# Attention scores in two column tiles of 64 and 48 sources, with both heads of a unit in shared banks

## What was changed

Each score matmul, and each row mask, becomes two: one with sources 0 to 63 of the block, which writes PSUM partitions 0 to 63, and one with sources 64 to 111, which writes 64 to 111. The scores of both heads lie one behind the other and are cut into banks together, so that an image fills 136 banks where it filled 176. The y product is cut into 8 quarters in place of 4 halves, the norm of v is computed per block of rows and per pair of heads, and all loops over images are written out as straight code.

```diff
+        SIDES = ((0, 64), (64, BP))
         NORMS = NW * PIX
+        tall2 = sum(window_reach(S // WINDOWS[MASKED])) + RB
...
-        def at_slot(w, u):
-
-            return (0, width(0, u), 2 * HALF)[w]
+        def at_slot(w, u, e=0):
+
+            both = width(0, u) + width(1, u)
+            return (e * both, e * both + width(0, u), 4 * HALF + e * tall2 * S)[w]
...
-        in_unit = [pieces((width(0, u) + width(1, u)) // S) for u in range(NU)]
-        first_chunk = [2 * sum(map(len, in_unit[:u])) for u in range(NU + 1)]
+        in_unit = [pieces(2 * (width(0, u) + width(1, u)) // S) for u in range(NU)]
+        first_chunk = [sum(map(len, in_unit[:u])) for u in range(NU + 1)]
...
-        Y_AT = [17, 19, 21, 23]
-        QK_AT = list(range(36, 44))
-        V_AT = list(range(44, 44 + NB))
+        Y_AT = list(range(15, 23))
+        QK_AT = list(range(32, 40))
+        V_AT = list(range(40, 40 + NB))
         others = sorted(Y_AT + QK_AT + V_AT)
-        NQK, NY, PLACES = len(QK_AT), len(Y_AT), NCH + len(others)
-        assert PLACES % RING == 0
+        NQK, NY, USED = len(QK_AT), len(Y_AT), NCH + len(others)
+        PLACES = -(-USED // RING) * RING
+        QUARTER = PIX // 4
...
-        sm = sb("sm", [BP, SLOTS, 2, 2, 2 * HALF + tall2 * S], F16)
+        sm = sb("sm", [BP, SLOTS, 2, 2 * (2 * HALF + tall2 * S)], F16)
...
-            with sp.Fori(1, B - 1) as b:
+            for b in range(1, B - 1):
...
-            def lengths(b):
-
-                dve.wait_ge(k.s_vf, since(NB * (b + 1)))
-                for a, z, t in sq:
-                    dve.tensor_tensor(t[:, 0:(z - a) * C], flat[:, a * C:z * C], flat[:, a * C:z * C],
-                                      ALU.mult).then_inc(k.s_sq, 1)
-                for i, (a, z, t) in enumerate(sq):
-                    dve.wait_ge(k.s_sq, since(2 * b + i + 1))
-                    dve.tensor_reduce(norm[:, 0, a * HEADS:z * HEADS],
-                                      t[:, 0:(z - a) * C].rearrange("p (h d) -> p h d", d=HD), AX.X, ALU.add
-                                      ).then_inc(k.s_n2, 1)
-
-            def norm_v(b):
+            def squares(b, t):
+                dve.wait_ge(k.s_vf, since(NB * b + t + 1))
+                dve.tensor_tensor(sq[:, t % 4], vf[:, t, :], vf[:, t, :], ALU.mult).then_inc(k.s_sq, 1)
+
+            def length(b, t):
+
+                dve.wait_ge(k.s_sq, since(NB * b + t + 1))
+                dve.tensor_reduce(norm[:, 0, t * HEADS:(t + 1) * HEADS],
+                                  sq[:, t % 4].rearrange("p (h d) -> p h d", d=HD), AX.X, ALU.add
+                                  ).then_inc(k.s_n2, 1)
+
+            def one_over_length(b):
                 dve.wait_ge(k.s_n1, since(b + 1))
                 dve.tensor_scalar(norm[:, 1, :], norm[:, 1, :], 1e-12, None, ALU.max
                                   ).then_inc(k.s_rn, 1)
                 dve.wait_ge(k.s_rn, since(2 * b + 1))
                 dve.reciprocal(norm[:, 1, :], norm[:, 1, :]).then_inc(k.s_rn, 1)
+
+            def v_norm(b, p):
...
+                for e in range(2 * p, 2 * p + 2):
+                    one = norm[:, 1, :].rearrange("p (t h) -> p t h", h=HEADS)[:, :, e:e + 1]
+                    at = vf[:, :, e * HD:(e + 1) * HD]
+                    dve.tensor_tensor(at, at, one.broadcast_to([BP, NB, HD]), ALU.mult).then_inc(k.s_vn, 1)
...
-            def low(b, u, e):
+            def low(b, u):
                 for i, (a, z) in enumerate(chunks(u)):
-                    n = chunk_at(u, e, i)
+                    n = chunk_at(u, i)
                     dve.wait_ge(k.s_hi, since(NCH * b + n + 1))
-                    dve.scalar_tensor_tensor(sm[:, u % SLOTS, e, 1, a:z], ring[0:BP, place(n) % RING, 0:z - a],
-                                             0.0, sm[:, u % SLOTS, e, 0, a:z], ALU.max, ALU.subtract
+                    dve.scalar_tensor_tensor(sm[:, u % SLOTS, 1, a:z], ring[0:BP, place(n) % RING, 0:z - a],
+                                             0.0, sm[:, u % SLOTS, 0, a:z], ALU.max, ALU.subtract
                                              ).then_inc(k.s_lo, 1)
...
-                mt, a = j // 2, j % 2 * HALF
+                mt, a = j // 4, j % 4 * QUARTER
                 dve.wait_ge(k.s_res, since(b + 1))
                 dve.wait_ge(k.s_y, since(NY * b + j + 1))
-                dve.scalar_tensor_tensor(xb[:, 1, mt, a:a + HALF], ring[:, bank, 0:HALF], so[:, 0:1],
-                                         xb[:, 1, mt, a:a + HALF], ALU.mult, ALU.add).then_inc(k.s_ysum, 1)
+                dve.scalar_tensor_tensor(xb[:, 1, mt, a:a + QUARTER], ring[:, bank, 0:QUARTER], so[:, 0:1],
+                                         xb[:, 1, mt, a:a + QUARTER], ALU.mult, ALU.add).then_inc(k.s_ysum, 1)
...
-            def score(b, u, e, i):
+            def score(b, u, i):
+
 
                 p, h, t = units[u]
-                head, (a, z) = 2 * p + e, chunks(u)[i]
-                bank = ring[0:BP, place(chunk_at(u, e, i)) % RING]
+                a, z = chunks(u)[i]
+                bank = ring[0:BP, place(chunk_at(u, i)) % RING]
                 first = True
-                for w in PSUM_MASKED:
-                    at, row = at_slot(w, u), rows(w, h, t)[0]
-                    lo, hi = max(a, at), min(z, at + width(w, u))
-                    if lo < hi:
-                        of = row * S + lo - at
-                        mm = pe.matmul(bank[:, lo - a:hi - a], stacks[:, 0, head, t * BP:(t + 1) * BP],
-                                       stacks[:, 1 + w, head, of:of + hi - lo], start=first, stop=True,
-                                       skip_group_check=True)
-                        first = False
-                for w in PSUM_MASKED:
-                    at, row = at_slot(w, u), rows(w, h, t)[0]
-                    up, down = window_reach(S // WINDOWS[w])
-                    for side, edge in ((0, RB * t - down), (1, RB * t + up + 1)):
-                        lo = max(a, at, at + (edge - row) * S)
-                        hi = min(z, at + width(w, u), at + (edge + RB - 1 - row) * S)
+                for e in range(2):
+                    head = 2 * p + e
+                    for w in PSUM_MASKED:
+                        at, row = at_slot(w, u, e), rows(w, h, t)[0]
+                        lo, hi = max(a, at), min(z, at + width(w, u))
                         if lo < hi:
-                            of = lo - at + (row - edge) * S
-                            mm = pe.matmul(bank[:, lo - a:hi - a], rowa[:], rowb[:, side, of:of + hi - lo],
-                                           start=False, stop=True, skip_group_check=True)
+                            of = row * S + lo - at
+                            for c, d in SIDES:
+                                mm = pe.matmul(bank[c:d, lo - a:hi - a],
+                                               stacks[:, 0, head, t * BP + c:t * BP + d],
+                                               stacks[:, 1 + w, head, of:of + hi - lo], start=first, stop=True,
+                                               skip_group_check=True)
+                            first = False
+                for e in range(2):
+                    for w in PSUM_MASKED:
+                        at, row = at_slot(w, u, e), rows(w, h, t)[0]
+                        up, down = window_reach(S // WINDOWS[w])
+                        for side, edge in ((0, RB * t - down), (1, RB * t + up + 1)):
+                            lo = max(a, at, at + (edge - row) * S)
+                            hi = min(z, at + width(w, u), at + (edge + RB - 1 - row) * S)
+                            if lo < hi:
+                                of = lo - at + (row - edge) * S
+                                for c, d in SIDES:
+                                    mm = pe.matmul(bank[c:d, lo - a:hi - a], rowa[:, c:d],
+                                                   rowb[:, side, of:of + hi - lo], start=False, stop=True,
+                                                   skip_group_check=True)
                 mm.then_inc(k.s_s, 1)
...
-                                       sm[:, u % SLOTS, e, half, at:at + m], start=first and i == 0, stop=True,
+                                       sm[:, u % SLOTS, half, at:at + m], start=first and i == 0, stop=True,
...
-                mt, h = divmod(j, 2)
+                mt, c = divmod(j, 4)
                 pe.wait_ge(k.s_otlo, since(KT * (b + 1)))
                 for kt in range(KT):
-                    mm = three_passes(pe, ring[:, bank, 0:HALF],
+                    mm = three_passes(pe, ring[:, bank, 0:QUARTER],
                                       lambda a: wo[:, a, kt, mt * 128:(mt + 1) * 128],
-                                      lambda a: ot[:, kt, a, h * HALF:(h + 1) * HALF], kt == 0, kt == KT - 1)
+                                      lambda a: ot[:, kt, a, c * QUARTER:(c + 1) * QUARTER], kt == 0,
+                                      kt == KT - 1)
```

(126 more changed lines are left out.)

7 lines of the change are left out of this document (1 added, 6 removed).

## What the kernel has to compute

```python
q = sigmoid(einsum('bchw,oc->bohw', gn(x), Wq)); k = sigmoid(... Wk)
v = v / max(norm(v, axis=1), 1e-12)
Ik, Ikv = integral(k), integral(einsum('bfhw,bghw->bfghw', k, v))
for w in (1, 2, 4):                     # boxes of 28, 14 and 7 pixels
    wk, wkv = box(Ik, 28 // w), box(Ikv, 28 // w)
    attn = einsum('bdhw,bdfhw->bfhw', q, wkv)
    outs.append(attn / (einsum('bdhw,bdhw->bhw', q, wk) + 1e-6))
return x + einsum('bchw,oc->bohw', concatenate(outs), Wout) + bout
```

## Baseline

| what | value |
|---|---|
| time, median of 3 runs | 5011.43 us (5005.9 to 5011.64) |
| the profiled execution | 5012.68 us, span 5010.9 us |
| granted TensorE clock, 4200 to 4350 us | 0.92 |
| residual copy L2082, once per image | first start 3814.9 us, eighth 4907.7 us: 156.1 us per image |
| chain of waits in 4200 to 4350 us, share of "issue" | 15.8% |
| DVE waiting for ACT (L1908 for L2052) from 3850 us on | 228.6 us |
| PEld of L2156 waiting for DVE L1908 from 3850 us on | 119.2 us |

### Its profile

One profiled execution on the slowest core, in us unless ns is written; L12 is line 12 of the kernel. 1 busy time (PEld: TensorE's weight loads), 2 busy tenths in 40 slices (PEclk: granted clock), 3 DMA queues, 4 the chain that ended last, 5 costly groups with the idle time before them and its releaser, 6 DMA issues. The chain is left out here.

```text
span 5010.9 us, 105867 instructions
## 1 busy us (share of the span) xinstructions
PE 4530.9 (90%) x42616; PEld 3382.1 (67%) x42616; DVE 2637.4 (53%) x4107; ACT 2249.6 (45%) x4153; POOL 642.7 (13%) x756
## 2 busy tenths in 40 slices
PE   4499999999999767899999999999969988899887
PEld 2298898998998734566666666666746555555554
DVE  5644444444444267444444444344437767776674
ACT  4534334334334167333333333333327656666564
POOL 0000000000000000000000000000005445454454
PEclk9799999999999988899999999999979988998898
DMA  4322312312312152412212213122122232322331
GB/s 166 90 57 74 90 56 74 91 55 74 91 55 74 40 181 94 106 55 64 86 59 82 65 54 95 50 86 62 55 68 80 75 91 80 95 74 67 93 83 49
DMA packets 166275, 392.98 MB, mean 78 GB/s; under 512 B 39334, under 2 KB 108438, under 8 KB 161612
## 3 DMA queue, kind: packets, MB, share of 16 engines
q1 hardware_dynamic: 165804, 386.44, 25.8%
HBM read 300.32 MB, written 66.18 MB: 73 GB/s over the span
## 5 line engine op out<-in xcount | busy, mean ns | idle before, releaser
L140 PE MATMUL m_ps_y<-weights,m_hh 128*112 128x512 f16 (+1 forms) x6720 | 1356.3, 358 | 21.3 <-DVE m_hh L1404 21.3
L140 PE MATMUL l_ps_h<-l_xo,weights 128*128 128x224 f16 (+1 forms) x13824 | 1196.5, 246 | 0.6 <-ACT l_h L964 0.6
L140 PEld LDWEIGHTS l_ps_h<-l_xo,weights 128*128 128x128 f16 x13824 | 1162.9, 96 | 34.5 <-issue 0.9
L140 PEld LDWEIGHTS m_ps_y<-weights,m_hh 128*112 128x112 f16 x6720 | 838.9, 130 | 454.2 <-DVE m_hh L1404 24.4
L1908 DVE SCALAR_TENSOR_TENSOR a_sm<-a_ring,a_sm 112x392 f16<-112x392 f32 (+9 forms) x1408 | 626.8, 492 | 253.3 <-ACT a_sm L2052 250.6
L2052 ACT ACTIVATE a_sm<-a_ring 112x392 f16<-112x392 f32 (+9 forms) x1408 | 558.2, 451 | 320.7 <-PE a_ring L2168 211.2
L1795 POOL TENSOR_TENSOR a_sm<-a_sm,a_mask 112x392 f16<-112x392 f16 (+4 forms) x640 | 524.2, 831 | 630.7 <-DVE a_sm L1908 573.3
L2189 PE MATMUL a_acc<-a_sm,a_v 112*64 112x392 f16 (+7 forms) x6720 | 540.6, 293 | 33.8 <-ACT a_raw L2035 23.0
L1427 DVE TENSOR_TENSOR m_y<-m_ps_y,m_y 112x512 f16<-112x512 f32 x280 | 177.7, 637 | 714.1 <-ACT m_y L1381 714.1
L1381 ACT ACTIVATE m_y<-m_ps_y 112x512 f16<-112x512 f32 x280 | 154.3, 551 | 826.5 <-PE m_ps_y L140 826.5
L2156 PE MATMUL a_ring<-a_stacks 128*112 128x336 f16 (+11 forms) x1984 | 430.1, 303 | 80.5 <-DVE a_sm L1908 53.9
(11 more groups left out here) (177 smaller groups left out, 4017.6 us busy)
## 6 DMA issues: line engine op xcount, KB each, us to landing
l_cm<-pos_d SPq DMA_DIRECT2D x56, 882.0 KB, 6.5
m_cm<-pos_d SPq DMA_DIRECT2D x56, 882.0 KB, 5.8
a_stacks<-q_d SPq DMA_DIRECT2D x288, 98.0 KB, 2.2
h_d<-l_h SPq DMA_DIRECT2D x56, 448.0 KB, 3.2
o_h<-h_d SPq DMA_DIRECT2D x56, 448.0 KB, 3.3
m_h<-h_d SPq DMA_DIRECT2D x56, 448.0 KB, 4.0
l_row<-pos_d SPq DMA_DIRECT2D x56, 441.0 KB, 8.2
m_row<-pos_d SPq DMA_DIRECT2D x56, 441.0 KB, 6.7
```

The lines of the kernel that those rows point to most:

```text
L140: mm = pe.matmul(out, lhs(a), rhs(b), start=start and i == 0, stop=stop and i == 2, skip_group_check=True)
```

## Expected

The prediction took PE, busy 136.1 of 150 us, as the busiest engine; 17 us from the tiles plus small terms gave 17 to 18 us an image, 141 us for eight, hence 4870 us, range 4765 to 4980 us.

## Timing with the edit

The kernel needs nearly the same time, 0.43% less.

The changed kernel takes 4986.54 us (median of 5 runs, 4985.84 to 4989.15) against 5008.74 us: a ratio of 0.9957, 95% interval 0.9946 to 0.9969. It is faster, by 22 us, where 139 us (5009 less 4870) were forecast; 4986.54 lies above the range of 4765 to 4980.

A forecast was written before the change was run, and what follows sets the result against it.

The forecast's parts named there:

- That a score's two tiles pass its columns faster: PE's scores and masks: a pair of tiles at the gathers' rate passes 1.55 columns per ns, 66,200 columns in 43 us.
- 34 us less: PE's scores and masks per image: 43 us at the gathers' rate in place of 77.2 us.
- the rival that they run one after the other: Score and mask columns pass twice on PE, 28 us more an image, perhaps half hidden; about 5120 us; slower overall 0.12.
- 17 us an image: Time saved per image by the tiles on PE, half of the 34 us less work.
- That half of the tiles' price is the image's saving: Of PE's 34 us less work, half, 17 us, shortens the image, as DVE and ACT end part of PE's waits.
- I count on half, 17 us: Half of PE's 34 us saving on scores and masks counted as time per image.
- That VectorE's 108 of 150 us leave room: DVE's own floor, 1.09 ns a column and 134 ns fixed per bank, leaves room for the gain.
- 1 us less: DVE per image: 40 fewer banks save 5 us, of which finer v and y work takes back about 4.
- Two us an image from straight code and smaller pieces of v: Less register work in waits and banks blocked for less time: 2 us an image, less the cost of more weight loads.

## Afterwards

### Why the prediction was right in direction and wrong in size

The kernel got 22 us faster, 5008.7 to 4986.5 us, where 139 us were forecast. The main cause of the small result is that PE's idle time in a steady image (1 to 6) rose from 16.6 to 32.1 us, 15.5 us, while its work fell by 16.7 us, so that an image fell from 156.5 to 155.2 us only.

**That a score's two tiles pass its columns faster: wrong as mechanism; the tiles saved PE work in another place.** The prediction read from the gathers, two 64-wide tiles with 3.1 columns per ns, that the two halves of a score would run together, and priced scores and masks by that rate, 34 us less. The halves do run together: in the changed kernel's trace they start 4 ns apart (median), so the rival that they run one after the other is out. The Trainium skill, page TensorE: Matmul & The Clock Gate, section "Why this matters for your kernels", says that outputs in distinct column groups run concurrently; this trace agrees. But one matmul of 112 sources passed its columns as fast as the pair does. Where PE did not stand still, a mask of 84 columns was followed by a score after 40 ns in the kernel before and after 37 ns in the changed one (medians). In a stretch of 150 us the busy time of scores and masks fell from 77.2 to 65.7 us, 11.5 us, and not by 34. These busy times also overlap one another: PE's groups in that stretch add up to 171.5 us where PE was busy for 136.1.

What the tiles take away is a delay at each change between scores and gathers. Kernel before, a mask of 84 columns and the gathers behind it (start, duration, instruction):

```profile
4412.34 0.20 PE L2168 MATMUL a_ring<-a_rowb,a_rowa 128*112 128x84 f16 x1
4412.47 0.55 PE L2189 MATMUL a_acc<-a_sm,a_v 112*64 112x280 f16 x6
```

The kernel before with the tiles and nothing else of the change:

```profile
4412.55 0.20 PE L2172 MATMUL a_ring<-a_rowb,a_rowa 128*48 128x84 f16 x2
4412.58 0.53 PE L2194 MATMUL a_acc<-a_sm,a_v 112*64 112x224 f16 x12
```

From the mask to the gather it is 0.13 us in the one and 0.03 us in the other; the medians of all such places in the images 1 to 6 are 133 and 37 ns. From a gather of 280 columns to a score they are 216 and 119 ns. The kernel before has some 139 such changes per image without a standstill, and at 0.1 us each they make some 14 us, an estimate from these times. A score behind a score starts some 40 ns sooner with the tiles too (medians of 46 and 7 ns beyond its columns at 2.4 per ns, 101 per image), another 4 us by the same estimate. Measured, PE's work fell by 14.1 us per image with the tiles alone, at a granted clock of 0.88 from 4200 to 4350 us in place of 0.92. With the tiles taken out of the changed kernel it took 5022.0 us, and with the tiles alone put into the kernel before that took 4977.4 us in place of 5009.8: they are worth 32 to 35 us either way.

**17 us an image: the size of the work saved, by luck.** PE's busy time per steady image fell from 139.9 to 123.2 us, 16.7 us. The prediction had 34 us less work and kept half of it as time; that the half equals the work that was saved is chance.

**That half of the tiles' price is the image's saving: the step that failed.** The term "I count on half, 17 us" was mis-sized: the whole change shortened a steady image by 1.3 us, and the tiles alone by 2.3 us in the kernel before, by 3.7 us in the changed one. PE was the busiest engine, not the one on which the image's length hung. About half of what the tiles saved on PE turned into waits of PE for VectorE's reads of the score banks: from 3850 us to the end these were 64.0 us in the kernel before and 110.8 us with the tiles alone, 55.3 us in the changed kernel without its tiles and 105.6 us with them.

An image also finishes the output of the one before and prepares q, k and v of the next: last sums, spread (a transfer that lays out the sums for their division), reciprocals, normalising on GpSimd, splits, y, store, residual, load, normalising, q and k, their store, and the 36 loads that bring q and k back for the scores. Each step stands at a fixed place of an in-order engine, counted in units, of which an image has 56. In one image of the changed kernel VectorE waited 4.0 us at unit 4, ScalarE 5.2 us at unit 11, and PE 4.0 and 5.4 us at the y and q products. The last two did not come from the faster PE: without the tiles PE waited for the same data 49.9 and 29.2 us from 3850 us on, with them 49.4 and 32.4 us, and in the kernel before 21.2 and 9.8 us. They came with the rest of the change, which has these products at earlier places.

One of the waits is shown by experiment. SyncE issued these 36 loads, 19.2 us, ahead of the spread for which VectorE waited at unit 4. With that order altered and nothing else, the changed kernel took 4960.1 us, 26 us less, PE's waits for VectorE's bank reads fell from 105.6 to 82.8 us, and the kernel before stayed at 5010.5 us. With 32 of the 36 loads left out and the order as it was it took 4954.9 us, so the rest does not hang on them. The Trainium skill, page DMA: Bandwidth & Descriptors, section "Issuing engines are not separate DMA queues", calls the sequencer's time to initiate a DMA usually small beside the DMA; here one issue took 0.53 us and such a load 2.3 us to land, which agrees, but 36 of them in a row held the queue for 19.2 us.

**That VectorE's 108 of 150 us leave room: right as throughput, and of little use.** In image 0, without the output steps of an earlier image, the change took the image from 137.8 to 126.4 us with VectorE busy 87% of it, and in steady images it is busy 75%. So VectorE's throughput alone was not what held them. The Trainium skill, page TensorEngine Tiling (Array Packing), section "PSUM Bottleneck", says that tiling speeds up TensorE but not the reading out of PSUM. VectorE's busy time per steady image indeed did not fall: it went from 114.0 to 115.8 us, where the prediction had 1 us less. Its bank reads saved some 4.5 us per image (626.8 to 590.9 us in eight images), and the rest of its work took more than that back.

**Two us an image from straight code and smaller pieces of v: wrong sign for the rest as a whole.** The whole change without its tiles took 5022.0 us, 13 us more than the kernel before, and a steady image 158.9 us, 2.4 us more. With its earlier places for the y, q and k work unit 14 went from 3.0 to 9.1 us and units 30 and 31 from 4.4 to 11.3 us, without the tiles; a part of that is the products that now stand there. Which of its parts costs how much wasn't separated.

**What stays open.** With SyncE's order altered PE still idles 28.9 us per image. Moving the output's steps later as well took 8.5 us from units 11 to 14 and gave 7.6 us back at units 22 to 29, for 4960.0 us: that these waits can be had as time is not shown. Nor is it shown what makes VectorE's bank reads late. VectorE itself waits for ScalarE, and ScalarE for PE (192.1 and 204.4 us from 3850 us on in the changed kernel), so the way of a bank through the three engines, with five banks in the ring, may set the pace as well as the fixed places do; no run had another number of banks.

### What to carry to other kernels

An engine that is busy 90% of a stretch doesn't set its length if other engines wait at fixed places for transfers: before taking its saving as time, walk the sequence that links one iteration to the next and ask at which place each engine would arrive early. Compare an iteration that lacks that sequence (the first, the last) with a steady one; here 11.4 us in image 0 against 1.3 us in a steady one told at once that the gain was lost in the steady images. When one engine gets faster, look again at the order of the DMA queue and at the places of the in-order steps. Read what a shape of matmul costs from the times between starts, at the changes from one shape to another too, and not from a group's busy time over its columns.

### What was not expected of the hardware

PE's standstills of some 4 us, for VectorE's bank reads and for the split of the sums, are followed by 4 us and more at half its clock. Windows of the changed kernel around them (stretch, its length, busy time of PE, PEld, DVE, ACT and POOL with counts, clock, DMA share, GB/s):

```profile
4363.00:4367.00 4.00, 1.93 (x32) 1.14 (x34) 2.85 (x7) 1.84 (x5) 1.64 (x2) 0.67 0.51 120
4367.00:4371.00 4.00, 4.00 (x44) 2.98 (x46) 1.83 (x4) 2.05 (x6) 0.45 (x1) 0.50 0.45 119
4371.00:4378.00 7.00, 6.66 (x136) 5.55 (x132) 4.15 (x7) 2.97 (x6) 7.00 (x8) 0.99 0.01 2
4378.00:4382.00 4.00, 0.00 (x0) 0.00 (x0) 0.52 (x1) 1.77 (x3) 4.00 (x7) 0.93 0.00 0
4382.00:4387.00 5.00, 0.90 (x12) 0.77 (x12) 4.99 (x8) 3.15 (x7) 0.44 (x1) 0.50 0.00 0
4387.00:4391.00 4.00, 3.86 (x30) 3.21 (x32) 0.42 (x1) 0.00 (x0) 0.00 (x0) 0.50 0.00 0
...
4395.00:4430.00 35.00, 33.61 (x574) 27.90 (x574) 22.95 (x45) 22.19 (x46) 16.36 (x21) 1.00 0.31 84
```

PE is idle from 4359.1 to 4363.2 us, has little work up to 4367 us, and from there to 4371 us it runs at 0.50 of its clock, 1.2 GHz; the next standstills, between 4378 and 4387 us, are followed by 0.50 up to 4391 us. Twelve matmuls of the y products took 2.12 us there, and later 18 of them take 1.69 us. In the stretch from 4395 to 4430 us, where PE is busy 33.6 of 35 us, the granted clock is 1.00, 2.4 GHz. The mean clock is about the same in both kernels (0.92 and 0.93 in 4200 to 4350 us), so this does not explain the difference between them, but PE's work right behind such a wait takes longer than elsewhere.
